# A fused four-layer kernel on one core: the third layer's per-batch weights stored in PSUM's order

## The chip, the cores and the metric

The kernel runs on one core of one Trainium2 chip. The metric is the device time of one execution in microseconds. One execution of it was also taken by the hardware profiler; its span, from the first to the last instruction, is a little shorter than the device time.

## What is computed

The input `x` has 128 batches of 32 tokens of 128 features in fp32; `cond_8` has 8 numbers for each batch. Four residual layers follow one another (L0 to L3; they are called the first to the fourth layer here, and the code numbers them 0 to 3):

```
x = x + L0(x, cond)   # mixture of 8 experts, top 2 of each batch, gelu MLP 128->512->128, plus a shared expert
x = x + L1(x, cond)   # x W_base^T + b + 2 * sum_e cond[b,e] (x A_e^T) B_e^T      (rank 16 adapters)
x = x + L2(x, cond)   # below
x = x + L3(x, cond)   # the expert argmax(cond[b]): silu MLP 128->256->128 with biases
```

The change lies in the third layer:

```
masked_w = weight * mask[None]                    # [8, 128 outputs o, 128 inputs t]
w_bot    = einsum('bg,got->bot', y, masked_w)     # one 128 x 128 matrix for each of the 128 batches
out      = einsum('bnt,bot->bno', x, w_bot) + bias
```

So each batch has weights of its own: 128 batches x 128 outputs x 128 inputs, 64 KB in each of the 128 partitions when the inputs lie on the partitions.

## The kernel before

Everything is written out by hand: each engine has its own instruction list, and semaphores order them. The activations are kept with features on the partitions (`residual`: feature, batch, token). Fp32 products in the first, second and fourth layer are made as sums of hi and lo parts (`split_product`, `both_products`; all their matmuls are recorded at line 1140 or 1211).

**Where the third layer's weights come from.** `gen` (PE, L1267) makes `w_bot` in 32 fills of one PSUM bank each. A fill holds 4 outputs (`OB`) times 128 batches, in that order: for each of its outputs, one small matmul (L1277, 48 rows, recorded as `cond_stack`, `w_stack`) gives a row of 128 batches. The fills go in pairs, one from each half of the rows of `w2_stack`. `gen_even` on ACT (L613) copies the even fill of a pair to SBUF, `gen_odd` on DVE (L1040) the odd one, so each engine makes 16 copies of 128 x 512. `GEN_STEP` (L252) says when: eleven pairs before the loop (L1302), two in its step -2, one in step -1 and two in step 0. The banks are six, used in turn; `gen` waits until both copies of the pair three before it are done.

In SBUF, `w_bot` is (batch, output): the 128 outputs of a batch are neighbours, and so a copy writes its elements 512 B apart.

**Where they are read.** `layer2(n)` (L1283, matmuls at L1290) does a group of 16 batches, eight groups in all: for each batch one fp32 matmul with the batch's `residual` (128 x 32) as the stationary and its `w_bot` (128 inputs x 128 outputs) as the moving operand. Four batches in a row write to four different quarters of the output's partitions. The result goes to a bank, DVE copies it to `tok` (L1022), PE turns it (L1299), DVE adds bias and residual (`x3_part`, L1029), and ACT places each batch in the slot of its expert (`place`, L595).

**The loop around it** (PE L1307, DVE L1047, ACT L619, POOL L462) runs the second and third layer as a pipeline over the eight groups. In a step g, PE turns the gathered rows of group g+2 (L1314), makes the adapter product of g+1 and the output of g (L1140), the fills of the step, turns the third layer's result of g-2 and does `layer2(g-1)`. DVE mixes the two gathered rows of group g+3 by their weights (`mix`, L1002 and L1004; group 0's mix is made ahead of the loop and group 1's first in step -2), makes `x1` (L1058), the scaled adapter product (L1064), the new residual (L1068), then the step's copies of `w_bot`. ACT and POOL make the hi and lo parts between them (L625, L631, L468, L472); POOL also issues the indirect DMAs that gather the first layer's results (L447), two for each group, and after the first six of them clears `x3_slots` by a memset (L459). The gathers wait for all stores of the first layer (`z_done`).

**What lies in the same memory.** `w_bot` begins at `A`. The fourth layer's up and gate biases (`b3`) lie in its first 16 KB, its scratch tiles from `A + 32768` on, its weights after its end. The SP queue loads `b3` (L389) after a wait for the last residual of the second layer (`l_x2`) and for two groups of `layer2` (`q_mm`, L388): in the old order the first 16 KB hold batches 0 to 31.

Of the kernel before, what the change touches and what calls it, by code (L numbers as in the profile page):

```python
# [39 lines left out]
P = 128  # L40
B, S, F = 128, 32, 128
E, I0, I3, R = 8, 512, 256, 16
TOPK, LAYERS = 2, 12
TB = P // S
# [5 lines left out]
NG = B // G  # L50
# [25 lines left out]
OB = 512 // B  # L76
# [35 lines left out]
def build(nc, consts_d, cond_d, xt_d, w0_d, w1_d, cond_er_d, b1_d, w2_d, mask_d, condt_d, b2_d, w3_d, b3_d, out_d):  # L112
# [5 lines left out]
    with ExitStack() as ctx:  # L118
# [3 lines left out]
        def sem(name):  # L122
            return ctx.enter_context(nc.semaphore(name))
# [5 lines left out]
        A = nc.sbuf_base - SIZE_ALL  # L129
# [5 lines left out]
        def at(name, offset, shape, dt=F32):  # L135
            return nc.alloc_sbuf_tensor_at(name, shape, dt, offset=offset)
# [5 lines left out]
        res = at("residual", RC, [P, B, S])  # L142
# [3 lines left out]
        h = at("hidden", RW + 4096, [P, 2, 512])  # L146
# [21 lines left out]
        b3l = at("b3_lo", RD + 17920, [P, E * B3 // P], F32R)  # L168


        wbot = at("w_bot", A, [P, B, F])
        wstk = at("w2_stack", RD, [64 + KY, F // 2, F], BF16)
        gath = at("gathered", A + 90112, [P, 3, TOPK, SC * F])
        hs = at("adapter_h", A + 102400, [P, 512])
# [57 lines left out]
        ps = ctx.enter_context(nc.psum_tensor("ps", [P, 8, 512], F32))  # L232

        def bank(n, width=512):
            return ps[:, n, 0:width]

        def gen_out(n):

            return F // 2 * (n % 2) + OB * (n // 2)
# [14 lines left out]
        def gen_bank(n):  # L254

            return 2 + n % 6 if n < 30 else 4 + n % 2
# [36 lines left out]
        gen_mm, gen_act, gen_dve = sem("gen_mm"), sem("gen_act"), sem("gen_dve")  # L293
# [6 lines left out]
        q_mm, q_tok, q_turn, q_x3g, q_x3 = (sem("l2_" + n) for n in ("mm", "tok", "turn", "x3_group", "x3"))  # L300
# [10 lines left out]
        def _(sp):  # L311
# [73 lines left out]
            up_gate = E * 2 * I3  # L385
            sp.wait_ge(l_x2, NG)
            sp.dma_start(b3d[:, :, :].rearrange("p a b -> p (a b)").bitcast(F32), rows[:, up_gate:]).then_inc(b3_rows, 16)
            sp.wait_ge(q_mm, NG // 4)  # L388
            sp.dma_start(b3[:, :, :].rearrange("p a b -> p (a b)").bitcast(F32), rows[:, :up_gate]).then_inc(b3_rows, 16)  # L389


# [8 lines left out]
        def _(pool):  # L400
# [23 lines left out]
            def bring(dst, src, table, i, used, ready):  # L424
                _, rows = nc.values_load_multi_w_load_instructions(
                    table[0:1, bass.ds(2 * TB * i, 2 * TB)], engines=POOL, min_val=0, max_val=B - 1,
                    skip_runtime_bounds_check_because="the table holds batches")
                for half in range(2):

                    pool.wait_ge(used, reusable(2 * i + half))  # L430
                    for q in range(TB):
                        last = pool.tensor_copy(dst[:, half, :, q, :],  # L432
                                                src[:, bass.ds(rows[TB * half + q], 1), :, :].rearrange("p a k s -> p (a k) s"))
                    last.then_inc(ready, 1)
# [63 lines left out]
        def _(act):  # L498
# [99 lines left out]
            def slots_of(n):  # L598
                _, slots = nc.values_load_multi_w_load_instructions(
                    slot3[0:1, n * G:(n + 1) * G], engines=ACTE, min_val=0, max_val=N3 - 1,  # L600
                    skip_runtime_bounds_check_because="the table holds slots")
                return slots
# [7 lines left out]
            def gen_even(fills):  # L610
                for n in fills:
                    act.wait_ge(gen_mm, n + 1)
                    act.copy(wbot[:, :, gen_out(n):gen_out(n) + OB].rearrange("p b o -> p o b"),  # L613
                             bank(gen_bank(n)).rearrange("p (o b) -> p o b", o=OB)).then_inc(gen_act, 1)

            gen_even(GEN_STEP[-3])


            for g in range(-2, NG + 2):  # L619
                if 0 <= g + 2 < NG:  # L620
                    n = g + 2
                    act.wait_ge(l_x1, n + 1)
                    if n >= 3:
                        act.wait_ge(l_o, n - 2)
                    act.copy(x1h[:, n % 3, :], x1[:, n % 3, :]).then_inc(l_x1h, 1)  # L625
                if 0 <= g + 1 < NG:
                    n = g + 1
                    act.wait_ge(l_hs, n + 1)
                    if n >= 2:
                        act.wait_ge(l_o, n - 1)  # L630
                    act.copy(hsh[:, n % 2, :], hs[:, :]).then_inc(l_hsh, 1)  # L631
                gen_even(GEN_STEP.get(g, ()))
                for e in W3_STEP.get(g, ()):
                    if e < E - 2:
                        if e >= 4:

                            act.wait_ge(l_turn, NG)
                        w3_hi_part(e)
                if g == 2:
                    act.wait_ge(x3_clear, 1)  # L640
                if g >= 2:
                    place(g - 2, slots_of(g - 2))
# [38 lines left out]
        def _(dve):  # L681
# [184 lines left out]
            for g in range(NG):  # L866
                for c in range(4):
# [5 lines left out]
                    n = 4 * g + c  # L873
# [105 lines left out]
            for i in range(PREP_FIRST, PREPARED):  # L979
                dve.wait_ge(z_free, reusable(i))  # L980
                for par in range(2):
                    tile(i, par)
                    n = 2 * (i - PREP_FIRST) + par
# [53 lines left out]
            def gen_odd(fills):  # L1037
                for n in fills:
                    dve.wait_ge(gen_mm, n + 2)
                    dve.tensor_copy(wbot[:, :, gen_out(n + 1):gen_out(n + 1) + OB].rearrange("p b o -> p o b"),  # L1040
                                    bank(gen_bank(n + 1)).rearrange("p (o b) -> p o b", o=OB)).then_inc(gen_dve, 1)

            gen_odd(GEN_STEP[-3])
            mix(0)


            for g in range(-2, NG + 2):  # L1047
                if g + 3 < NG:
                    mix(g + 3)
                if 0 <= g + 2 < NG:  # L1050
                    n = g + 2
# [7 lines left out]
                if 0 <= g + 1 < NG:  # L1059
                    n = g + 1  # L1060
# [5 lines left out]
                if 0 <= g < NG:  # L1066
                    dve.wait_ge(l_o, g + 1)
                    dve.scalar_tensor_tensor(out=cols(g), in0=grp(bank(2)), scalar=b1[:, 0:1], in1=grp(x1[:, g % 3, :]),  # L1068
                                             op0=ALU.add, op1=ALU.add).then_inc(l_x2, 1)
                gen_odd(GEN_STEP.get(g, ()))  # L1070
                if g > NG:
                    _, slots = nc.values_load_multi_w_load_instructions(
                        slot3[0:1, B - G // 2:B], engines=DVE, min_val=0, max_val=N3 - 1,
                        skip_runtime_bounds_check_because="the table holds slots")
                if g >= 2:
                    x3_part(g - 2)
                if g > NG:

                    dve.wait_ge(q_x3g, NG)
                    for j in range(G // 2, G):  # L1080
                        last = dve.tensor_copy(x3s[:, bass.ds(slots[j - G // 2], 1), :].rearrange("p a s -> p (a s)"),
                                               x3g[:, (NG - 1) % 3, j, :])
# [50 lines left out]
        def _(pe):  # L1133
# [149 lines left out]
            def layer2(n):  # L1283
                pe.wait_ge(l_x2, n + 1)
                if n >= 2:
                    pe.wait_ge(q_tok, n - 1)
                for j in range(G):
                    b = n * G + j
                    q = j % TB
                    last = pe.matmul(ps[q * S:(q + 1) * S, 4 + n % 2, j // TB * F:(j // TB + 1) * F], res[:, b, :], wbot[:, b, :],  # L1290
                                     start=True, stop=True)
                last.then_inc(q_mm, 1)

# [13 lines left out]
            for g in range(-2, NG + 2):  # L1307
                if g + 2 < NG:
                    n = g + 2
# [3 lines left out]
                    for s in range(SC):  # L1313
                        last = pe.transpose(bank(0)[:, s * P:(s + 1) * P], gath[:, n % 3, 0, s * F:(s + 1) * F], ident)  # L1314
                    last.then_inc(l_turn, 1)
                if 0 <= g + 1 < NG:
                    n = g + 1
# [20 lines left out]
                if 1 <= g <= NG:  # L1338
                    layer2(g - 1)
# [96 lines left out]
```

## Time and profile before

| | |
|---|---|
| median of 3 runs | 514.95 us |
| the runs | 512.21, 514.95, 520.93 us |
| profiled execution | 512.21 us, span 510.5 us |
| PE busy | 441.3 us, 86% of the span |
| DVE busy | 328.9 us, 64% |
| ACT busy | 251.6 us, 49% |
| POOL busy | 184.1 us, 36% |
| mean granted TensorE clock | 0.923 of full speed |

PE is the matmul engine (TensorE), PEld its loading of stationary operands, DVE the vector engine, ACT the scalar engine, POOL GpSimd, SP the engine that issues most DMAs. Busy shares are means over the whole span; the stages differ much. The first layer fills the time up to about 321 us, the second and third run from there to about 393, the fourth after that.

### The profile page before, as it was taken

To read this page: it belongs to the slowest core of one execution; us is meant where nothing else is said; L and a number is where in the kernel's file an instruction comes from. 1 tells how busy PE (TensorE), PEld (TensorE's weight loads), DVE (VectorE), ACT (ScalarE), POOL (GpSimd) and SP (SyncE) were. 2 spreads that over 40 slices of the span, in tenths; PEclk is the share of its full clock that TensorE was granted. 3 is DMA by queue.
4 is the path that set the end of the run, shared out by engine and by line. 5 is a ranking of instruction groups with operands and counts; after the bars stand their busy time and mean duration, and the time that the engine had idled before them with its cause. 6 is when DMAs were issued, how large, how long until landed. Compare 5 with 4: busy or idle time off the path is not lost.

```text
span 510.5 us, 11030 instructions
## 1 busy us (share of the span) xinstructions
PE 441.3 (86%) x2571; PEld 345.8 (68%) x2572; DVE 328.9 (64%) x614; ACT 251.6 (49%) x618; POOL 184.1 (36%) x412
## 2 busy tenths in 40 slices
PE   3878679899999999999999895547984999999994
PEld 2656557668888888888888785335663666666662
DVE  4789977965565555655688552898988244455442
ACT  5545545545554555455554452845576244444441
POOL 0544433532222222222222220467873034444443
PEclk9888978999999999999999997757899589999997
DMA  8211231020000100001000382723330000000000
GB/s 293 97 62 62 68 115 64 1 74 22 21 21 21 31 21 21 21 21 30 21 21 21 85 116 40 238 57 99 82 125 5 2 21 26 26 26 26 21 26 26
DMA packets 20785, 27.71 MB, mean 54 GB/s; under 512 B 6492, under 2 KB 15964, under 8 KB 20670
## 3 DMA queue, kind: packets, MB, share of 16 engines
q1 hardware_dynamic: 18272, 20.82, 14.1%
q0 software_dynamic: 2496, 6.69, 4.2%
q8 instruction: 7, 0.11, 0.1%
q14 instruction: 10, 0.08, 0.1%
HBM read 19.59 MB, written 7.91 MB: 54 GB/s over the span
## 4 chain that ended last, share of the span: by engine, by line
PE 69%; DVE 19%; DMA 4%; issue 3%; POOL 2%; SPq 1%; ACT 1%; POOLq 0%; DVEq 0%; ACTq 0%
PE ps L1140 35%; PE ps L1211 16%; PE ps L1232 6%; DVE hidden_lo L855 4%; PE ps L1349 3%; PE ps L1353 3%; DVE w_bot L1040 3%; PE ps L1360 3%; DMA layer_slots<-tile_out 3%; DVE hidden L851 2%; PE ps L1366 2%; DVE x L1058 1%; DMA b<-in_b_layer 1%; POOL x_lo L468 1%; DVE gathered L1002 1%
## 5 line engine op out<-in xcount | busy, mean ns | idle before, releaser
L1140 PE MATMUL ps<-expert_weights,tile_x 128*128 x420 | 110.2, 398 | 4.6 <-issue 2.6
L432 POOL CAST tile_x<-x_hi_lo 128x64 fp32r x280 | 54.2, 233 | 149.3 <-PE ps L1140 143.2
L904 DVE TENSOR_TENSOR hidden<-gelu_out,ps 128x512 f32<-128x512 f32 x70 | 48.1, 688 | 63.6 <-PE ps L1140 51.3
L1140 PEld LDWEIGHTS ps<-expert_weights,tile_x 128*128 128x128 f32 x420 | 74.2, 188 | 20.7 <-issue 8.6
L1211 PE MATMUL ps<-expert_weights,hidden_hi 128*128 x280 | 76.6, 306 | 0.0
L1211 PE MATMUL ps<-expert_weights,hidden_lo 128*128 x280 | 70.5, 284 | 0.0
L1140 PE MATMUL ps<-x_hi_lo,shared_weights 128*128 (+1 forms) x192 | 58.4, 448 | 9.0 <-DVE x_hi_lo L700 7.9
L566 ACT CAST hidden_hi<-ps 128x512 fp32r<-128x512 f32 x70 | 41.1, 588 | 46.0 <-PE ps L1232 46.0
L560 ACT ACTIVATE gelu_out<-ps 128x512 f32<-128x512 f32 x70 | 42.0, 600 | 39.4 <-PE ps L1140 39.4
L908 DVE TENSOR_TENSOR hidden_lo<-ps,hidden_hi 128x512 fp32r<-128x512 f32 x70 | 48.4, 692 | 17.5 <-ACT hidden_hi L566 17.4
L1140 PEld LDWEIGHTS ps<-x_hi_lo,shared_weights 128*128 128x128 f32 x192 | 41.6, 218 | 19.4 <-DVE shared_weights L695 7.6
L1211 PEld LDWEIGHTS ps<-expert_weights,hidden_hi 128*128 128x128 f32 x280 | 53.9, 193 | 0.2 <-issue 0.2
L1211 PEld LDWEIGHTS ps<-expert_weights,hidden_lo 128*128 128x128 f32 x280 | 54.0, 193 | 0.0
L1099 DVE TENSOR_TENSOR hidden<-silu_out,ps 128x256 f32<-128x256 f32 x38 | 16.0, 422 | 54.8 <-ACT silu_out L651 54.8
L1232 PE MATMUL ps<-constants,hidden 128*128 128x128 f32 x280 | 42.8, 276 | 5.7 <-DVE hidden L904 5.7
L1232 PEld LDWEIGHTS ps<-constants,hidden 128*128 128x128 f32 x280 | 35.3, 142 | 15.1 <-DVE hidden L904 6.1
L414 POOL TENSOR_TENSOR expert_weights<-weight_stage,expert_weights 128x1536 f32 x8 | 29.1, 3632 | 43.4 <-ACT expert_weights L535 43.4
L486 POOL DMA_INDIRECT out<-tile_out,out_row_of_store x38 | 37.2, 979 | 18.6 <-SPq L395 8.5
L1140 PE MATMUL ps<-hidden_hi,shared_weights 128*128 128x512 f32 x64 | 28.9, 451 | 16.0 <-DVE hidden_lo L855 16.0
L651 ACT ACTIVATE silu_out<-ps 128x256 f32<-128x256 f32 x38 | 14.7, 386 | 54.0 <-PE ps L1353 54.0
L524 ACT ACTIVATE gelu_out<-ps 128x512 f32<-128x512 f32 x32 | 19.1, 597 | 35.2 <-PE ps L1140 35.1
L1140 PE MATMUL ps<-w_hi_lo,tile_x 128*128 x114 | 35.6, 424 | 0.0
(183 smaller groups left out, 777.5 us busy)
## 6 DMA issues: line engine op xcount, KB each, us to landing
weight_stage<-in_w_layer SPq DMA_DIRECT2D x8, 768.0 KB, 4.4
layer_slots<-tile_out SPq DMA_DIRECT2D x70, 64.0 KB, 1.5
w_hi_lo<-in_w_layer SPq DMA_DIRECT2D x6, 384.0 KB, 4.0
x_raw<-in_x_feature SPq DMA_DIRECT2D x4, 512.0 KB, 6.1
layer_weight_parts<-w_parts SPq DMA_DIRECT2D x3, 256.0 KB, 3.4
w_stack<-layer_weight_parts SPq DMA_DIRECT2D x2, 384.0 KB
w_raw<-in_w_layer SPq DMA_DIRECT2D x2, 384.0 KB, 5.1
out<-tile_out,out_row_of_store POOLq DMA_INDIRECT x38, 2.2
```

The costliest lines, as they stand in the source:

```text
L414: pool.tensor_tensor(wx[:, bass.ds(e, 1), 1, :].rearrange("p a n -> p (a n)"), stage[:, 1 - half, :], wx[:, bass.ds(e, 1), 0, :].rearrange ...
L432: last = pool.tensor_copy(dst[:, half, :, q, :], src[:, bass.ds(rows[TB * half + q], 1), :, :].rearrange("p a k s -> p (a k) s"))
L486: pool.indirect_dma_start(out_d.rearrange("b s f -> (b s) f"), bass.IndirectOffsetOnAxis(ap=row_now[:, k:k + 1], axis=0), osb[:, k, :], No ...
L524: act.activation(gt[:, c % 2, :], bank(2 * (c % 2)), ACT.Gelu_apprx_tanh).then_inc(sh_gelu, 1)
L560: act.activation(gt[:, par, :], bank(2 * par), ACT.Gelu_apprx_tanh).then_inc(m_gelu, 1)
L566: act.copy(hh[:, par, :], bank(4 + par)).then_inc(m_hi, 1)
L855: dve.tensor_tensor(hl[:, c % 2, :], h[:, c % 2, :], hh[:, c % 2, :].bitcast(F32), ALU.subtract).then_inc(sh_lo, 1)
L904: dve.tensor_tensor(h[:, par, :], gt[:, par, :], bank(2 * par + 1), ALU.mult).then_inc(m_mul, 1)
L908: dve.tensor_tensor(hl[:, par, :], bank(4 + par), hh[:, par, :].bitcast(F32), ALU.subtract).then_inc(m_lo, 1)
L1140: last = pe.matmul(out, w[a], m[b], start=start and n == 0, stop=stop and n == 2)
L1211: last = pe.matmul(halves, v[:, c * P:(c + 1) * P], down, start=start and c == 0 and n == 0, stop=last_stop and c == inner // P - 1 and n ...
L1232: last = pe.transpose(bank(4 + par)[:, c * P:(c + 1) * P], h[:, par, c * P:(c + 1) * P], ident)
```

## The change

`w_bot` gets the shape (batch half, output, batch in the half). A copy from a bank now writes, in each half, 4 outputs x 64 batches that are neighbours in SBUF: two runs of 256 elements. The matmuls read a batch's 128 outputs with a step of 64 elements (256 B). Since the first 32 KB now hold batches 0 to 63, the load of `b3` waits for four groups of `layer2` in place of two.

```diff
-        wbot = at("w_bot", A, [P, B, F])
+        wbot = at("w_bot", A, [P, 2, F, B // 2])
...
-            sp.wait_ge(q_mm, NG // 4)
+            sp.wait_ge(q_mm, NG // 2)
             sp.dma_start(b3[:, :, :].rearrange("p a b -> p (a b)").bitcast(F32), rows[:, :up_gate]).then_inc(b3_rows, 16)
...
-                    act.copy(wbot[:, :, gen_out(n):gen_out(n) + OB].rearrange("p b o -> p o b"),
-                             bank(gen_bank(n)).rearrange("p (o b) -> p o b", o=OB)).then_inc(gen_act, 1)
+                    act.copy(wbot[:, :, gen_out(n):gen_out(n) + OB, :],
+                             bank(gen_bank(n)).rearrange("p (o h b) -> p h o b", o=OB, h=2)).then_inc(gen_act, 1)
...
-                    dve.tensor_copy(wbot[:, :, gen_out(n + 1):gen_out(n + 1) + OB].rearrange("p b o -> p o b"),
-                                    bank(gen_bank(n + 1)).rearrange("p (o b) -> p o b", o=OB)).then_inc(gen_dve, 1)
+                    dve.tensor_copy(wbot[:, :, gen_out(n + 1):gen_out(n + 1) + OB, :],
+                                    bank(gen_bank(n + 1)).rearrange("p (o h b) -> p h o b", o=OB, h=2)).then_inc(gen_dve, 1)
...
-                    last = pe.matmul(ps[q * S:(q + 1) * S, 4 + n % 2, j // TB * F:(j // TB + 1) * F], res[:, b, :], wbot[:, b, :],
+                    last = pe.matmul(ps[q * S:(q + 1) * S, 4 + n % 2, j // TB * F:(j // TB + 1) * F], res[:, b, :], wbot[:, b // (B // 2), :, b % (B // 2)],
                                      start=True, stop=True)
```

## Rows read from the trace of the kernel before

**Rows 1.** The page's chain that ended last: shares of the span by engine and line.
```profile
PE 69%; DVE 19%; DMA 4%; issue 3%; POOL 2%; SPq 1%; ACT 1%; POOLq 0%; DVEq 0%; ACTq 0%
PE ps L1140 35%; PE ps L1211 16%; PE ps L1232 6%; DVE hidden_lo L855 4%; PE ps L1349 3%; PE ps L1353 3%; DVE w_bot L1040 3%; PE ps L1360 3%; DMA layer_slots<-tile_out 3%; DVE hidden L851 2%; PE ps L1366 2%; DVE x L1058 1%; DMA b<-in_b_layer 1%; POOL x_lo L468 1%; DVE gathered L1002 1%
```

**Rows 2.** Stretches: us; PE, PEld, DVE, ACT, POOL busy; clock, DMA share, GB/s.
```profile
321.50:333.00 11.50, 5.08 (x88) 3.07 (x88) 11.00 (x13) 11.49 (x13) 7.52 (x7) 0.71 0.83 272
333.00:352.00 19.00, 13.11 (x74) 9.17 (x75) 17.05 (x19) 8.43 (x11) 13.02 (x11) 0.55 0.23 64
352.00:391.00 39.00, 30.48 (x360) 22.82 (x358) 36.46 (x48) 24.96 (x126) 25.85 (x21) 0.96 0.27 83
```

**Rows 3.** Chain of waits, 321 to 400 us: start, us, what.
```profile
322.12 10.72 DVE w_bot L1040 x11
332.83 3.22 DVE gathered L1002
...
338.10 1.05 DVE x L1058
...
350.68 2.14 DVE w_bot L1040 x2
...
387.88 1.06 PE ps L1290 x32
```

**Rows 4.** Instructions on tile `w_bot`: durations min/median/max in ns, first and last start.
```profile
L1290 PE MATMUL ps<-w_bot,residual x256: 272/273/297, 353.0 to 388.6; 128*32 128x128 f32 x128
L1040 DVE COPY w_bot<-ps x16: 1111/1160/1236, 322.1 to 351.6; 128x512 f32<-128x512 f32 x16
L613 ACT COPY w_bot<-ps x16: 1089/1150/1376, 322.7 to 351.0; 128x512 f32<-128x512 f32 x16
```

**Rows 5.** Lines L1022 and L566, as rows 4: copies from PSUM to contiguous SBUF.
```profile
L1022 DVE COPY layer_tokens<-ps x8: 669/690/729, 356.4 to 389.0; 128x512 f32<-128x512 f32 x8
...
L566 ACT CAST hidden_hi<-ps x70: 586/588/589, 112.6 to 318.3; 128x512 fp32r<-128x512 f32 x70
```

**Rows 6.** Tile `gathered`: group 0's second gather, then group 1's, each with its landing.
```profile
L447 POOL DMA_INDIRECT gathered<-layer_slots,gather_rows x1: 958/958/958, 325.4 to 325.4; - x1
...
DMA to landing us min/median/max: 5.4/5.4/5.4
...
L447 POOL DMA_INDIRECT gathered<-layer_slots,gather_rows x1: 956/956/956, 327.9 to 327.9; - x1
...
DMA to landing us min/median/max: 4.2/4.2/4.2
```

**Rows 7.** Timeline of POOL and DVE, 320 to 345 us, and all mixes (L1002).
```profile
331.37 4.39 POOL L459 MEMSET x_slots<- 128x5120 f32 x1
...
332.62 3.42 DVE L1002 TENSOR_SCALAR gathered<-gathered,gather_weights 128x512 f32<-128x512 f32 x1
336.08 0.75 DVE L1004 SCALAR_TENSOR_TENSOR gathered<-gathered,gather_weights 128x512 f32<-128x512 f32 x1
...
L1002 DVE TENSOR_SCALAR gathered<-gathered,gather_weights x8: 453/482/3422, 332.6 to 370.5; 128x512 f32<-128x512 f32 x8
```

**Rows 8.** Timeline of DVE, 341 to 354 us; in brackets the idle time and its releaser.
```profile
346.14 0.59 DVE L1002 TENSOR_SCALAR gathered<-gathered,gather_weights 128x512 f32<-128x512 f32 x1 [1.30 <-DMA gathered<-layer_slots,gather_rows]
```

**Rows 9.** Timeline of PE, 358 to 392 us, and DVE's last copy from a block.
```profile
368.54 0.50 PE L1140 MATMUL ps<-x_hi,w_hi_lo 128*128 128x512 f32 x1 [0.94 <-POOL x_lo L468]
...
371.28 1.08 PE L1290 MATMUL ps<-w_bot,residual 128*32 128x128 f32 x32
...
379.17 0.50 PE L1140 MATMUL ps<-x_hi,w_hi_lo 128*128 128x512 f32 x1 [0.54 <-POOL x_lo L468]
...
381.38 0.60 PE L1299 MATMUL ps<-constants,layer_tokens 128*128 128x128 f32 x4
...
382.92 0.50 PE L1140 MATMUL ps<-x_hi,w_hi_lo 128*128 128x512 f32 x1
...
388.95 0.69 DVE L1022 COPY layer_tokens<-ps 128x512 f32<-128x512 f32 x1 [0.29 <-PE ps L1290]
```

**Rows 10.** Timeline of SP, 380 to 391 us.
```profile
386.36 0.25 SPq L389 DMA_DIRECT2D b_up_gate<-layer_bias_split  x1
```

## The prediction, made before the change was run

> **What bounds the kernel now.** I began with the engines and the chain that ended last [rows 1]. TensorE holds 69% of that chain, most of it in the two expert layers, which the change doesn't touch; the line to notice is the vector engine's copy into `w_bot` (L1040) with 3%, some 15 us. The table of stretches [rows 2] says where it lies: from 321.5 to 333 us, where the third layer's per-batch weights are made, the vector and scalar engines are busy without a gap and TensorE less than half the time; from 333 to 352 and from 352 to 391, where the second and third layer are pipelined, the vector engine is still at 90% or more. The chain cut to 321 to 400 us [rows 3] gives the order of work: eleven copies in 10.72 us, then a 3.22 us mix of the gathered rows, the first turn and `x1`, two copies, and at 350.68 two copies more. Only at the end of the stretch (387.88) does a block of the matmuls that read `w_bot` stand in the chain. So there are two places for the change: the copies, which are on the chain, and the matmuls that read what they leave, which mostly are not.
>
> **The copies.** They are not altered in number: 16 on each engine, of 512 elements per partition. Before, each element goes 512 B from the last; after, a copy writes two runs of 256 neighbours. Strided, one takes 1160 ns on the vector engine and 1150 ns on the scalar engine [rows 4]. The same shape from PSUM into contiguous SBUF takes 690 ns (L1022) and, as a cast, 588 ns (L566) [rows 5]. I take the latter as the new durations: input and element count agree, and the short hops in the new PSUM reading (runs of 64) are far from a hop at each element. Back to back the strided copies come every (10.72 - 1.16)/10 = 0.96 us, so 0.20 us of each is covered by the next. With a cover of 0.06 to 0.20 us a contiguous one comes every 0.49 to 0.63 us; I take 0.55. Saved per copy: 0.33 to 0.47, taken as 0.41 us. The scalar engine, being the quicker of the two, doesn't bind. TensorE doesn't either: it is busy less than half of that stretch at the present pace [rows 2], and runs up to three pairs of banks ahead of the copies.
>
> **First stretch.** Eleven copies end at 322.12 + 10 x 0.55 + 0.69 = 328.3 us in place of 332.84. But those 4.5 us are not gained: what is late next is a DMA and then GpSimd. The second gather of group 0 is issued at 325.39 and lands 5.4 us later, at 330.8 [rows 6]; it comes from GpSimd's queue, which waits for the first layer's stores and not for the copies. So the mix of group 0 (L1002) starts at about 330.85. At 331.37 GpSimd begins its 4.39 us memset of `x_slots` [rows 7]. In the trace of before, the mix fell into it and took 3422 ns in place of the 482 ns of its fellows, ending 0.28 us after the memset [rows 7]; whatever it shares with GpSimd, it was held until then. Now it runs ahead of the memset by half a microsecond. Group 1's mix doesn't: its second gather is issued at 327.91 and lands 4.2 us later, at 332.1, inside the memset. It will be the one that is held until 336.04, and since the vector engine takes it ahead of group 0's `x1`, that `x1` (L1058) can start at 336.04 + 0.05 + 0.66 = 336.75 in place of 338.10. **Gain 1.35 us**; with the memset pushed back by the mix 0.85, and nothing if the mix loses the race.
>
> **The copies inside the loop.** Two come after `x1` of group 0, one in the next step, two at 350.68. The first three are worth 3 x 0.41 = 1.2 us of vector time, but the chain passes through `x1_hi`, GpSimd's gathers and its `x_lo` there, and the mix at 346.14 waited 1.30 us for a gather [rows 8]; I let 0.35 us of the 1.2 through. The two at 350.68 stand straight in the chain [rows 3] and carry 2 x 0.41 = 0.8 us into a vector engine that is 36.46 us busy in the next 39 [rows 2]. Nothing later takes this back as long as the matmuls keep pace.
>
> **The matmuls that read with a step.** 128 of them, each recorded twice, in eight blocks of 32 records; a block takes 1.08 us and each record 273 ns [rows 4, 9]. Four of them run side by side: four full-width transposes of the same 128 columns take 0.60 us, so one is worth (0.60 - 0.273)/3 = 0.109 us, and 32 in a row would be 3.5 us. Before, columns are neighbours; after, they are 256 B apart. No row shows TensorE reading a moving operand so. Bounds: nothing below, as the columns are as many and neighbours are the least that can be asked; above, by the nearest row, the vector engine, to which a hop at every element costs 470 ns in 512 elements, 0.92 ns each. Put on 128 columns that is 118 ns, which takes a record's share from 0.109 to 0.227 us, and a block from 1.08 to about 2.0. I take nothing: TensorE spends 0.109 us / 128 = 0.85 ns on a column, nearly the 0.92 ns of a hop, so a hop that runs beside the column's own work is all but covered; the upper end holds if it is added. At the upper end the first four blocks hide it: before the next product TensorE sat idle 0.94 us at 368.54 [rows 9]. The last four don't: the idle time is 0.54 at 379.17 and none at 382.92, and behind the last block the vector engine was already waiting [rows 9]. At 0.95 us more per block that is 0.4 + 3 x 0.95 = 3.3 us.
>
> The Trainium skill speaks against this edit. Its page Advanced Engine Details and Errata (section SBUF Cachelines) has it that an access which goes to another 16-byte line each time pays a penalty, and that two hits on a line are needed to hide the memory's delay; the new step leaves one hit per line. The vector engine's copies agree with that; for TensorE no run here shows it, and the sum by that rule is the second rival's.
>
> **The wait on the SP queue.** The load of `b3_up_gate` now waits for four blocks in place of two. It is issued at 386.36 behind a wait for the last `x2` [rows 10], while the fourth block ended at 371.28 + 1.08 = 372.36 [rows 9]. Cost nothing: that last `x2` hides it, with 14 us to spare, and behind it on that queue stand only the credits for the last layer's output. Were the cover gone, the bias, and with it the next layer's first product, would be late by as much as the fourth block ended after the last `x2`.
>
> **Sum.** 1.35 + 0.35 + 0.8 = 2.5 us off a profiled time of 512.21 (span 510.5 and 1.7 around it): 509.7. Bounds 0.85 and 3.7 for the copies, 0 and 3.3 for the matmuls. The profiled run is the lowest of the three shown; their median, 514.95, is 2.7 above it, and I expect a median to lie as far above again: 512.4.
>
> **The rivals** (times against 512.21).
> 1. The mix loses the race: the gather lands after 331.37, and 4.5 us of free vector time end in the same memset. The margin is 0.5 us, and the landings of two neighbouring gathers differ by 1.2 us [rows 6]. Only the copies at 350.68 and a little more count: -0.85, 511.4.
> 2. The hop is added to each column, and the step about doubles those blocks: -2.5 + 3.3 = +0.8, 513.0. For it stands the vector engine's price for a hop; against it that a column has 0.85 ns anyway.
> 3. **Slower**: the four matmuls side by side now share a line or a bank and are served one after the other. A block goes from 1.08 to 3.5 + 0.2 = 3.7 us, 2.6 more; eight make 21, of which the idle gaps hide about 4.4 (0.95 in each of the first four blocks and 0.54 once). -2.5 + 16.4 = +13.9, 526.1. It is slower than before from 0.9 us per block, and beyond 2% from 2.2. For it: four neighbouring batches lie in the same 16 bytes. Against: before, the four also read one address pattern at the same time at no visible cost.
> 4. Both mixes get ahead of the memset: group 1's would end near 333.3 in place of 338.0, and 4.7 + 0.35 + 0.8 make -5.9, 506.3. It needs a landing 0.8 us sooner, or a later memset.
> 5. The copies don't get quicker, because something else than the step made them slow: 512.2. Two engines with the same 1.15 us speak against it, since contiguous they differ.
>
> **How the numbers follow.** Forecast 0.60, rivals 0.14, 0.13, 0.08, 0.02 and 0.03. A difference under 2% (10 us) can't be told from none here. Faster by more would need several mechanisms at once: 0.02. Slower by more is the third rival: 0.08. The rest, 0.90. The range takes in the forecast at its best (512.2 - 3.7 = 508.5, less a little), rivals 1, 2 and 5 with the median's 2.7 (515.7), and, since the three runs shown reach 520.93, part of that scatter above: 508 to 519.
>
> **What would show it.** L1040 at about 690 ns and L613 near 590; eleven copies ending near 328; group 0's L1002 short and group 1's long; L1290's blocks still 1.08 us. A block of 2 us or more, with idle vector time ahead of L1022, makes the matmul term wrong; a long L1002 of group 0 the race; L1040 over 1 us the whole premise.

## The result, and the profile after

The changed kernel takes 537.95 us (median of 12 runs, 532.28 to 546.51), the kernel before 514.88 beside it (12 runs, 508.45 to 535.07): a ratio of **1.0487** with the interval 1.0431 to 1.0543. It is slower, above the whole predicted range. Its profiled execution has 534.62 us and a span of 532.9, with a mean granted clock of 0.926 against 0.923.

Totals of single executions also move with the clock that the fourth layer happens to be granted, as the windows in the part on the experiments show. So a **stage** is compared below: from the start of the first generating matmul (L1277) to the fourth layer's first product (L1349). It took 73.12 us before and 95.48 after, **22.36 us more**. The span grew by 22.4: the stage's 22.36, 1.9 behind it, less 1.85 by which it began earlier, in work that the change doesn't touch.

Instructions on tile `w_bot` of the kernel after, with the columns of [rows 4]:

```profile
L1290 PE MATMUL ps<-w_bot,residual x256: 395/607/862, 351.0 to 408.8; 128*32 128x128 f32 x128
L1040 DVE COPY w_bot<-ps x16: 672/682/692, 320.3 to 349.3; 128x512 f32<-128x512 f32 x16
L613 ACT COPY w_bot<-ps x16: 567/590/660, 320.9 to 348.6; 128x512 f32<-128x512 f32 x16
```

The copies are what the prediction made them, 682 and 590 ns. The matmuls aren't: a record takes 607 ns in place of 273. The timeline of DVE and POOL around the eleven copies shows where the copies' gain went (start, us, engine; in brackets the idle time and its releaser):

```profile
320.27 6.67 DVE L1040 COPY w_bot<-ps 128x512 f32<-128x512 f32 x11 [0.50 <-PE ps L1277]
...
329.20 5.00 DVE L1002 TENSOR_SCALAR gathered<-gathered,gather_weights 128x512 f32<-128x512 f32 x1 [2.25 <-DMA gathered<-layer_slots,gather_rows]
329.54 4.38 POOL L459 MEMSET x_slots<- 128x5120 f32 x1
...
336.25 1.06 DVE L1058 TENSOR_TENSOR x<-ps,residual 128x512 f32<-128x512 f32 x1
```

Eleven copies end 6.67 us after the first start; [rows 3] had 10.72. Then DVE is idle for 2.25 us, until the gather lands, and the mix takes 5.00 us, though it began 0.34 us ahead of the memset. Both end within 0.3 us of each other, as in [rows 7], and `x1` starts 16.42 us after the first generating matmul in both kernels. None of the 4 us is left in this kernel.

The timelines of the blocks of the third layer's matmuls, with every engine, show the loss. The first two blocks of the kernel after, and the sixth:

```profile
350.98 3.57 PE L1290 MATMUL ps<-w_bot,residual 128*32 128x128 f32 x32
351.04 3.96 DVE L1058 TENSOR_TENSOR x<-ps,residual 128x512 f32<-128x512 f32 x1
...
361.14 3.68 DVE L1064 TENSOR_TENSOR adapter_h<-ps,cond_er 128x512 f32<-128x512 f32 x1
361.27 3.76 PE L1290 MATMUL ps<-w_bot,residual 128*32 128x128 f32 x32
361.27 3.73 ACT L625 CAST x_hi<-x 128x512 fp32r<-128x512 f32 x1 [4.28 <-DVE x L1058]
...
393.44 4.29 DVE L1068 SCALAR_TENSOR_TENSOR residual<-ps,b,x 128x512 f32<-128x512 f32 x1 [0.43 <-PE ps L1140]
393.56 3.94 ACT L606 CAST w_hi_lo<-w_hi_lo 128x768 fp32r<-128x768 f32 x1
393.76 3.57 PE L1290 MATMUL ps<-w_bot,residual 128*32 128x128 f32 x32
393.95 4.07 POOL L472 TENSOR_TENSOR adapter_lo<-adapter_h,adapter_hi 128x512 fp32r<-128x512 f32 x1
```

A block takes 3.48 to 3.80 us in place of 1.08 [rows 9]. And most instructions that DVE, ACT or POOL have under way in a block last until about its end: `x1` in 3.96 us where its line usually has 1.07, the cast L625 in 3.73 in place of 0.62, L606 in 3.94 in place of 0.83, L472 in 4.07 in place of 1.28. Not all are held to the end: ACT's placements (L595, usually 0.21 us) take up to 1.95 within the last two blocks, and its cast L625 in the fifth takes 2.26 and ends 1.6 us ahead of the block. On DVE one instruction per block is held: 3.96, 3.68, 4.19, 3.69, 4.11, 4.29, 4.38 and 3.67 us, 32.0 together, where their lines usually take 7.9. That is 24 us of vector time.

Windows over the part of the stage from the first of these blocks to the last, before and then after (us; PE, PEld, DVE, ACT, POOL busy; clock, DMA share, GB/s):

```profile
352.90:389.00 36.10, 28.92 (x352) 21.89 (x351) 33.56 (x44) 23.14 (x113) 24.63 (x19) 0.95 0.30 90
```

```profile
350.90:410.00 59.10, 49.27 (x352) 34.36 (x351) 57.05 (x43) 37.57 (x114) 29.89 (x20) 0.94 0.18 55
```

With nearly the same instructions this part is 23.0 us longer, and DVE is busy 23.5 us more: it was at 93% and is at 97%, so what it loses, the stage loses. The granted clock is the same, at 0.95 and 0.94. The chain that ended last, cut to this stretch of the kernel after, goes through the held instructions, not through L1290. In the later blocks the time in which DVE is held stands there as "issue", time for which the chain names no wait:

```profile
351.04 3.96 DVE x L1058
...
361.24 3.58 DVE adapter_h L1064
...
368.58 4.21 DVE x L1058
...
393.91 3.63 issue
...
399.97 3.60 issue
```

The page's shares of the whole chain, to be read against [rows 1]:

```profile
PE 65%; DVE 20%; issue 6%; DMA 5%; POOL 2%; ACT 1%; SPq 1%; DVEq 0%; POOLq 0%; ACTq 0%
```

The copies into `w_bot` had 3% there and are no longer among the lines that it lists, and still DVE has 20% in place of 19%, while "issue" went from 3% to 6%: the held time has gone into both. The shares alone would not have shown what happened. The bias load behind the longer wait is issued at

```profile
404.38 0.24 SPq L389 DMA_DIRECT2D b_up_gate<-layer_bias_split  x1
```

while the fourth block had ended at 377.59 + 3.56 = 381.15: as predicted, the last `x2` hides that wait, now with 23 us to spare.

### The profile page after: what moved, and what is told of

It is laid out like the page before. It is cut to its first block, busy times and chain, and to the rows that moved or that the text cites. A ratio compares the mean times of both kernels' runs of the same rounds, so it can differ in the third digit from the quotient of the medians.

```text
span 532.9 us, 11030 instructions
## 1 busy us (share of the span) xinstructions
PE 459.9 (86%) x2571; PEld 356.8 (67%) x2572; DVE 348.6 (65%) x614; ACT 257.6 (48%) x618; POOL 188.7 (35%) x412
## 4 chain that ended last, share of the span: by engine, by line
PE 65%; DVE 20%; issue 6%; DMA 5%; POOL 2%; ACT 1%; SPq 1%; DVEq 0%; POOLq 0%; ACTq 0%
PE ps L1140 32%; PE ps L1211 15%; PE ps L1232 6%; DVE hidden_lo L855 4%; PE ps L1349 3%; PE ps L1353 3%; PE ps L1360 3%; DMA layer_slots<-tile_out 3%; DVE x L1058 2%; DVE hidden L851 2%; PE ps L1366 2%; DVE gathered L1002 1%; DMA gathered<-layer_slots,gather_rows 1%; DMA b<-in_b_layer 1%; POOL x_lo L468 1%
## 5 line engine op out<-in xcount | busy, mean ns | idle before, releaser
L1140 PE MATMUL ps<-x_hi_lo,shared_weights 128*128 (+1 forms) x192 | 56.4, 436 | 9.4 <-DVE x_hi_lo L700 8.3
L566 ACT CAST hidden_hi<-ps 128x512 fp32r<-128x512 f32 x70 | 41.1, 587 | 46.1 <-PE ps L1232 46.1
L1140 PEld LDWEIGHTS ps<-x_hi_lo,shared_weights 128*128 128x128 f32 x192 | 40.3, 211 | 19.2 <-DVE shared_weights L695 7.9
```

Source lines behind the costliest of these rows:

```text
L566: act.copy(hh[:, par, :], bank(4 + par)).then_inc(m_hi, 1)
L1140: last = pe.matmul(out, w[a], m[b], start=start and n == 0, stop=stop and n == 2)
```

## Experiments

Fifteen kernels were run. A stage time belongs to one traced execution; it is used because the totals scatter. These windows (columns as above) are the fourth layer of the kernel before and of the first experiment, the same 494 matmuls under a granted clock of 0.90 and 0.74:

```profile
393.00:510.00 117.00, 108.09 (x494) 72.73 (x494) 50.44 (x157) 46.96 (x158) 44.01 (x75) 0.90 0.06 22
```

```profile
392.00:529.00 137.00, 129.66 (x494) 86.81 (x494) 49.41 (x152) 45.74 (x150) 44.11 (x75) 0.74 0.05 18
```

| kernel | stage, us | against before | a block of L1290, us | start to `x1`, us |
|---|---|---|---|---|
| before | 73.12 | | 1.08 | 16.42 |
| after | 95.48 | +22.36 | 3.48 to 3.80 | 16.42 |
| copies only | 72.06 | -1.06 | 1.08 | 16.43 |
| step only | 97.67 | +24.55 | 3.54 | 16.42 |
| one quarter, neighbours | 85.11 | +11.99 | 3.68 | 16.41 |
| one quarter, step 256 B | 112.41 | +39.29 | 7.10 | 16.43 |
| 256 B, streams 64 B apart | 75.00 | +1.88 | 1.93 | 16.42 |
| 256 B, streams 16 B apart | 75.01 | +1.89 | 1.93 | 16.43 |
| step 240 B | 75.04 | +1.92 | 2.05 | 16.44 |
| step 128 B | 77.81 | +4.69 | 2.92 | 15.07 |
| step 64 B | 75.51 | +2.39 | 2.06 | 16.43 |
| step 16 B | 74.78 | +1.66 | 2.03 | 16.41 |
| step 8 B | 73.56 | +0.44 | 1.12 | 16.43 |
| batch order, PSUM stepped | 73.00 | -0.12 | 1.08 | 16.41 |
| the same, clear on ACT | 69.16 | -3.96 | 1.08 | 12.52 |
| before, clear on ACT | 71.52 | -1.60 | 1.08 | 13.51 |
| step 8 B, clear on ACT | 68.05 | -5.07 | 1.13 | 11.61 |

Each stage is one trace, and differences of a microsecond between them are not safe: copies alone, the step of 8 B and batch order have equally quick copies and blocks of 1.08 to 1.12 us, and stages from 72.06 to 73.56. The step of 128 B had its first `x1` 1.35 us sooner than its fellows (more in the part on why the prediction was wrong), so beside them its stage is better read as 79.2, an estimate.

### The two halves of the change

Copies only: the copies of after, and the matmuls read 128 neighbours, which are not the batch's own weights.

```diff
+        wflat = wbot[:, :, :, :].rearrange("p h o b -> p (h o b)").rearrange("p (b o) -> p b o", o=F)
-  res[:, b, :], wbot[:, b // (B // 2), :, b % (B // 2)],
+  res[:, b, :], wflat[:, b, :],
```

> The copies of the change alone: PSUM's order in memory, but the matmuls read 128 neighbours (so they read other elements than the batch's own). If the step in the matmuls is the whole loss: blocks of 1.08 us again, and the time 0 to 1.5 us under the kernel before (ratio 0.997 to 1.0), because the mix is still held by the memset. If the new copies or what they free cost something themselves (rival): above 1.005.

Step only: the copies of before, and the matmuls read the flat tensor with a step of 64 elements, again other elements than the batch's own. It also has the change's longer wait on the SP queue.

```diff
+        wstep = wbot[:, :, :].rearrange("p b o -> p (b o)").rearrange("p (h o b) -> p h o b", h=2, o=F)
-  res[:, b, :], wbot[:, b, :],
+  res[:, b, :], wstep[:, b // (B // 2), :, b % (B // 2)],
```

> The step alone: copies as before, matmuls reading 256 B apart (again other elements than the batch's own). If the step is the whole loss: blocks of 3.5 to 3.8 us, the instructions of the other engines that run during a block 2.5 us longer, and the time 20 to 24 us above the kernel before (ratio 1.04 to 1.047). If part of the loss is the copies' (rival): clearly less, under 1.03.

Tile `w_bot`, copies only and then step only:

```profile
L1291 PE MATMUL ps<-w_bot,residual x256: 272/273/298, 351.4 to 386.1; 128*32 128x128 f32 x128
L1041 DVE COPY w_bot<-ps x16: 669/677/691, 320.7 to 349.4; 128x512 f32<-128x512 f32 x16
```

```profile
L1291 PE MATMUL ps<-w_bot,residual x256: 419/622/890, 355.2 to 415.3; 128*32 128x128 f32 x128
L1041 DVE COPY w_bot<-ps x16: 1110/1158/1247, 324.3 to 353.8; 128x512 f32<-128x512 f32 x16
```

Copies only had 527.57 us (median of 4, 512.48 to 531.28) beside 519.94 of before (7 runs, 509.32 to 535.47), too wide a scatter to tell a microsecond; by its stage it gains 1.06 us. Step only had 544.54 (537.97 to 548.85), and its stage is 24.55 longer. The halves add up to 23.5, against 22.36 for the whole change. So the loss is the step's. The faster copies are worth little where they stand: 1.06 us here, 0.12 in batch order, and with the step of 8 B nothing, as that stage is 0.44 us longer.

### One stream, and four side by side

All four matmuls of a group of four write to the first quarter, so that they follow one another; three quarters of the output are left out. Once on the kernel before, once on after.

```diff
-  ps[q * S:(q + 1) * S, 4 + n % 2, j // TB * F:(j // TB + 1) * F],
+  ps[0:S, 4 + n % 2, j // TB * F:(j // TB + 1) * F],
```

> Kernel before, but all matmuls of a block write to the first quarter of the output's partitions, so that no two run side by side (the results of the other quarters are left out). Control for the next: a block of 32 x 0.109 + 0.2 = about 3.7 us, and the other engines' instructions of their usual length during it.

> The changed kernel with all matmuls of a block in the first quarter (the other quarters' results are left out). Theory one (stepped reads of all streams share one server, about one element per 0.87 ns): a single stream never asked for more, so the block stays at 3.6 to 3.8 us. Theory two (each stepped stream is about four times slower by itself): 12 to 14 us. Do the other engines still stop during the block? Theory one says yes if the server is full all the time, as in the changed kernel.

Timelines, neighbours first, then the step of 256 B:

```profile
373.21 3.68 PE L1290 MATMUL ps<-w_bot,residual 128*32 128x128 f32 x32
373.95 0.62 ACT L625 CAST x_hi<-x 128x512 fp32r<-128x512 f32 x1 [3.27 <-DVE x L1058]
374.44 1.18 DVE L1068 SCALAR_TENSOR_TENSOR residual<-ps,b,x 128x512 f32<-128x512 f32 x1
```

```profile
375.98 7.10 PE L1290 MATMUL ps<-w_bot,residual 128*32 128x128 f32 x32
376.34 1.19 DVE L1068 SCALAR_TENSOR_TENSOR residual<-ps,b,x 128x512 f32<-128x512 f32 x1
376.45 0.62 ACT L631 CAST adapter_hi<-adapter_h 128x512 fp32r<-128x512 f32 x1
376.55 1.30 POOL L468 TENSOR_TENSOR x_lo<-x,x_hi 128x512 fp32r<-128x512 f32 x1 [4.39 <-ACT x_hi L625]
```

One behind the other, 31 records and then a last one of 0.273 us make the 3.68 with neighbours, 0.110 us each; with the step the last has 0.393 us and the others (7.10 - 0.393)/31 = 0.216. **The hop adds about as much again**, 0.106 us for 128 columns or 0.83 ns for each, where the second rival's price was 0.118. But the others aren't stopped: L1068 takes 1.19 us inside the block and POOL's `x_lo` 1.30. One stepped stream costs time on TensorE and nothing elsewhere; what holds the other engines needs several side by side. Neither theory put down for this run, 3.6 to 3.8 us and 12 to 14, met the 7.10; and the four streams of the kernel after, with 3.48 to 3.80, still need only half of it.

### Which steps, and which neighbours

First on after's layout, with only the columns read changed (other elements than the batch's own): the four streams 64 B apart, then 16 B apart, each still with a step of 256 B; and a step of 240 B with neighbouring streams.

```diff
-  wbot[:, b // (B // 2), :, b % (B // 2)],
+  wbot[:, b // (B // 2), :, b % 4 * 16 + b % (B // 2) // 4],                             # 64 B apart
+  wbot[:, b // (B // 2), :, b % 4 * 4 + b % (B // 2) // 16 * 16 + b % 16 // 4],          # 16 B apart
+  wflat[:, (b // 64) * 8192 + b % 64:(b // 64) * 8192 + b % 64 + 127 * 60 + 1:60],   # 240 B
```

> The changed kernel, but the four matmuls that run side by side read columns 16 elements (64 B) apart in place of neighbours (so they read other batches' elements); step 256 B as before. Theory neighbours (four streams meet in the same 16 bytes and wait for each other): the block falls to 8 x 0.217 + 0.2 = about 1.9 us, and the other engines run freely. Theory common limit (hops of all streams share one server however far apart): 3.5 to 3.8 us, other engines stopped.

> The changed kernel (step 256 B) with the four matmuls side by side reading columns 4 elements (16 B) apart in place of neighbours (so they read other batches' elements); at 64 B apart the block was 1.93 us. Theory same line (they collide because they ask for the same 16 bytes): 1.9 to 2.0 us. Theory same 64 bytes (a coarser unit serves one at a time): 3.5 us, other engines stopped.

> The changed kernel with a step of 60 elements (240 B) in place of 64 (256 B) in the matmuls (so they read other elements). Theory power of two (all hops of a stream fall into one bank, and the four streams into the same): block 1.9 us or less. Theory neighbours or common limit: 3.5 to 3.8 us still.

Then whole, complete kernels with other steps: the layout (batch / r, output, r) with r = 2, 4, 16 and 32, so that a batch's outputs stand 8, 16, 64 and 128 B apart.

```diff
-  wbot = at("w_bot", A, [P, 2, F, B // 2])
+  wbot = at("w_bot", A, [P, B // r, F, r])
...
+  dve.tensor_copy(wbot[:, :, gen_out(n + 1):gen_out(n + 1) + OB, :], bank(gen_bank(n + 1)).rearrange("p (o h b) -> p h o b", o=OB, b=r))
...
+  wbot[:, b // r, :, b % r],
```

> Complete layout (batch/2, output, batch mod 2): the matmuls step 8 B, two elements of a stream in each 16 bytes. By the rule of two hits per line: block 1.08 us and ratio 0.995 to 1. If every step above one element costs: block 2 us or more, ratio over 1.005.

> Complete layout (batch/4, output, batch mod 4): the matmuls step 16 B, one element per 16 bytes, the copies write runs of 16 elements. Theory one hit per line (any hop to another 16 bytes costs): single streams at 0.217 again; with four neighbours a block of 3.5 us, ratio 1.04. Theory far hops (only steps over 16 B cost, or all four streams are served by one line): block 1.08 us, and the time that of the copies alone, ratio 0.995 to 1.

> Complete layout (batch/16, output, batch mod 16): step 64 B, neighbours side by side. Theory bank: four places to go to, streams a little apart in time meet less often: 2.0 us or a little above. Theory any power of two from 64 B on: 3.6 us.

> Complete layout (batch/32, output, batch mod 32): step 128 B, the four matmuls side by side read neighbours. Known so far, with neighbours: 16 B and 240 B give blocks of 2.0 us, 256 B gives 3.6 with the other engines stopped. Theory bank (the address bits below 256 B choose where a read is served, so a stream with a step of 128 B has two places to go to, and four streams in one line meet in them): a block between 2.0 and 3.6 us, or 3.6. Theory only 256 B: 2.0 us.

The first block of each in its PE timeline, one fence per kernel: steps of 8, 16, 64 and 128 B, then 256 B with streams 64 B and 16 B apart.

```profile
355.46 1.12 PE L1290 MATMUL ps<-w_bot,residual 128*32 128x128 f32 x32
```

```profile
350.67 2.03 PE L1290 MATMUL ps<-w_bot,residual 128*32 128x128 f32 x32
```

```profile
355.26 2.06 PE L1290 MATMUL ps<-w_bot,residual 128*32 128x128 f32 x32
```

```profile
348.64 2.92 PE L1290 MATMUL ps<-w_bot,residual 128*32 128x128 f32 x32
```

```profile
354.43 1.93 PE L1290 MATMUL ps<-w_bot,residual 128*32 128x128 f32 x32
```

```profile
354.18 1.93 PE L1290 MATMUL ps<-w_bot,residual 128*32 128x128 f32 x32
```

There are two effects, and the runs part them. **A step of 8 B is almost free** (1.12 us), **one of 16 B about doubles the block** (2.03), and 64 B (2.06) and 240 B (2.05) cost no more than that. Neither theory put down for 16 B, a block of 3.5 us or of 1.08, met this. In the stage it comes to 74.8 to 75.5 us, 1.2 to 3.5 above the kernels with quick copies and short blocks, of the order of the 3.3 that the prediction's upper bound gave. The Trainium skill, on its page Advanced Engine Details and Errata (section SBUF Cachelines), asks for two hits on a 16-byte line to hide the memory's delay; these rows agree, as 8 B gives two fp32 hits per line and 16 B one.

The second effect needs a step of 256 B, or in part 128 B (2.92), and streams next to one another. The same 256 B with the four streams 16 B apart, and so in four different 16-byte lines, gives 1.93 us. With the four in one line it gives 3.5 to 3.8 and holds DVE, ACT and POOL. At 240 B, again in neighbouring elements, the effect is gone as well. So it isn't the shared 16 bytes alone nor the 256 B alone, but both. An inference in line with these runs: the memory is served in units of 16 bytes whose pattern repeats every 256 B, so that four streams with that step, side by side, all ask one unit all the time: 32 x 128 = 4096 reads in about 3.5 us are 0.85 ns each, the pace of one column [rows 9]. For 128 B, with two units in turn, it gives only a lower bound, 1.7 us against 2.92 measured. No run shows the units themselves.

In total time, 8 B gives 514.18 us (10 runs; ratio 0.9983, interval 0.9914 to 1.0053), 16 B 521.19 (4 runs; 1.0132, 0.9879 to 1.0385). The kernels with one execution each had 517.62 us (streams 64 B apart), 517.37 (16 B apart), 516.78 (step 240 B), 512.11 (128 B), 534.67 (64 B), and 522.00 and 552.02 (one quarter, neighbours and stepped); they are read by their stages alone.

### Copies in batch order, and the memset

If the step must stay off TensorE's operand and off the SBUF side of the copies, it can go into PSUM: the generating matmul writes its row of batches with a step of `OB`, the copy is then contiguous within a batch's four outputs, and `w_bot` keeps its old order.

```diff
+  out = bank(gen_bank(n)).rearrange("p (b o) -> p b o", o=OB)[:, :, k]
...
+  dve.tensor_copy(wbot[:, :, gen_out(n + 1):gen_out(n + 1) + OB], bank(gen_bank(n + 1)).rearrange("p (b o) -> p b o", o=OB))
```

> Another way to quick copies: TensorE writes each fill with a step, so that the bank holds (batch, output), and the copies read it in order and write runs of 4 outputs, 512 B apart; layer 3's memory is as before and its matmuls read 128 neighbours. Theory memset (what the quick copies free is lost in the mix that is held by GpSimd's memset): copies near 0.68 us, blocks 1.08, ratio 0.996 to 1.0. If writing PSUM with a step slows the generating matmuls (rival): the first eleven pairs take as long as before or longer.

It keeps the mix held, so three kernels also take the memset from GpSimd: a copy of zeros on ACT, after the first eleven fills. It is put on the kernel just described, on before, and on the step of 8 B.

```diff
-  pool.memset(x3s[:, :, :], 0.0).then_inc(x3_clear, 1)
...
+  act.wait_ge(z_done, 16 * T0)
+  act.wait_ge(consts_done, 4)
+  act.copy(x3s[:, :, :].rearrange("p (a b) s -> p a (b s)", b=4), ident_r[:, P:2 * P].bitcast(F32)[:, None, :].to_broadcast([P, (N3 + 2 * TB) // 4, P])).then_inc(x3_clear, 1)
```

> The kernel of the run before in this call with the clearing of x_slots moved from GpSimd's memset to a copy of zeros on the scalar engine, behind its eleven copies. Theory memset: group 0's mix is short (0.5 us), the first x1 comes 3 to 4 us sooner against the start of the generating matmuls, ratio 0.990 to 0.995. If the mix was held by something else on GpSimd (the gathers' own issue, rival): it stays long or starts late, ratio as the run before.

> The kernel before with the clearing on the scalar engine alone. Theory memset: the mix is short here too, but the scalar engine ends its slow copies at 333.4 us and clears until about 338, so the first x1_hi waits for it: 0 to 2 us sooner, ratio 0.996 to 1.0. If the freed mix is worth its 3 us by itself: ratio 0.994 or less.

> The layout with pairs of batches (step 8 B, blocks of 1.12 us) with the clearing on the scalar engine. Theory memset: as the layout alone minus 3 to 4 us, ratio 0.990 to 0.995 and level with the kernel that orders PSUM by batch.

Timelines: batch order with the memset on GpSimd, the same with the clear on ACT, then before with the clear on ACT (in these two the mix has the line L1004, and `x1_hi` L627).

```profile
333.59 4.95 DVE L1002 TENSOR_SCALAR gathered<-gathered,gather_weights 128x512 f32<-128x512 f32 x1 [2.08 <-DMA gathered<-layer_slots,gather_rows]
333.88 4.38 POOL L459 MEMSET x_slots<- 128x5120 f32 x1
```

```profile
333.34 0.95 POOL L447 DMA_INDIRECT gathered<-layer_slots,gather_rows  x1 [0.30 <-issue]
333.67 0.48 DVE L1004 TENSOR_SCALAR gathered<-gathered,gather_weights 128x512 f32<-128x512 f32 x1 [1.78 <-DMA gathered<-layer_slots,gather_rows]
```

```profile
328.32 0.43 DVE L1004 TENSOR_SCALAR gathered<-gathered,gather_weights 128x512 f32<-128x512 f32 x1
328.79 4.54 ACT L618 COPY x_slots<-identity_zero_identity 128x5120 f32<-128x5120 f32 x1
...
333.15 0.68 ACT L627 CAST x_hi<-x 128x512 fp32r<-128x512 f32 x1
```

With the memset the mix takes 4.95 us, though it starts 0.29 us ahead of it. Without it the mix takes 0.48, while GpSimd issues a gather beside it: the memset held it, not the issue. `x1` then comes 3.9 us sooner (12.52 after the start), and nearly all of it reaches the end of the stage: -3.96 against -0.12 with the memset in place. On the kernel before the move gains only 1.60, since ACT, busy with the slower copies, clears from 328.79 to 333.33 and the first `x1_hi` starts behind that.

In batch order alone the kernel has 514.46 us beside 513.40 of before (10 runs; ratio 1.0024, 0.994 to 1.0108), no gain, as the copies alone gave hardly any. With the clear on ACT it has **507.18** (6 runs; ratio 0.9871, interval 0.9774 to 0.9968), the step of 8 B with the same clear 510.58 (12 runs; 0.9925, 0.9869 to 0.9982). Both intervals lie below 1, the gains below 2%, and the intervals overlap. That the first `x1` comes after 11.61 us in the latter and 12.52 in the former is not the layout's doing: group 1's second gather landed 10.32 and 11.31 us after the start. The clear alone has 508.08 (5 runs; 0.9894, 0.9781 to 1.0007), which reaches 1.

## Why the prediction was wrong

- **The copies** were right: 682 and 590 ns against 690 and 588 taken, and eleven in 6.67 us where 6.19 were forecast.
- **The first stretch, -1.35**, failed by its margin. Group 0's mix did start ahead of the memset, by 0.34 us where half a microsecond was forecast, but that didn't free it: it took 5.00 us. The step assumed that whoever starts first gets through. In seven experiments the mix started 0.25 to 0.63 us ahead, and it was held in each; in two more its gather landed only after the memset had begun, as the first rival had it. In one, with the step of 128 B, the gather landed sooner, 8.74 us after the first generating matmul in place of 9.34. There it started 0.94 us ahead and took 0.48, group 1's mix was held, and `x1` came 1.35 us sooner, the gain forecast. So the mechanism was there, the lead too small, and which lead a run gets hangs on the landing of a DMA. Step of 128 B, then streams 16 B apart, the longest lead that was held:

```profile
327.61 0.48 DVE L1002 TENSOR_SCALAR gathered<-gathered,gather_weights 128x512 f32<-128x512 f32 x1 [1.66 <-DMA gathered<-layer_slots,gather_rows]
...
328.55 4.38 POOL L459 MEMSET x_slots<- 128x5120 f32 x1
328.92 4.29 DVE L1002 TENSOR_SCALAR gathered<-gathered,gather_weights 128x512 f32<-128x512 f32 x1
```

```profile
332.07 5.29 DVE L1002 TENSOR_SCALAR gathered<-gathered,gather_weights 128x512 f32<-128x512 f32 x1 [1.97 <-DMA gathered<-layer_slots,gather_rows]
332.70 4.38 POOL L459 MEMSET x_slots<- 128x5120 f32 x1
```

- **The matmuls, taken as 0 with 3.3 above**, is the step that made the sum wrong by more than 20 us: against the copies alone the step cost 95.48 - 72.06 = 23.4. "A hop that runs beside the column's own work is all but covered" was the first error: the hop is added, 0.106 us on a record of 0.110. The vector engine's row gave the size, and the choice went to the wrong end of the bound. That part is the small one (2.9 us by the streams 64 B apart against the copies alone).
- The upper end itself was too low, since it priced one stream and TensorE alone. The **third rival** had the mechanism's place (four streams in one 16-byte line) and the block's length, 3.7 against 3.5 to 3.8 measured, and was given 0.08. Its argument against, that the four read one address pattern before at no visible cost, rested on reads that move on through all the lines together; at 256 B, by the inference above, they don't. That its length came out is in part luck: it took four streams in a row at the neighbours' pace, while stepped streams one behind the other took 7.10. Its time, 526.1, was still 8 us short of the profiled 534.62: it let idle TensorE time hide 4.4 us, and put the cost on TensorE, while the blocks hold DVE, which has hardly any idle time to give. The 24 us of vector time that the held instructions lost agree with the 23.4 of the step.
- **The wait on the SP queue** cost nothing, as said.

Second and third rival both had a part: the added hop in every kernel with a step of 16 B or more, the meeting in one line at 256 B with neighbouring streams. They had been given one chance each, as if one excluded the other, and neither foresaw what cost most, that the other engines are held.

## What to carry to other kernels

A layout change moves a stride from one reader to another, so price the new reader per element for its own stream, then ask what the streams beside it read at that moment: a step of two fp32 was almost free here, one of 16 B doubled the matmul, and one of 256 B, shared by four streams that read neighbouring elements, held the other engines too. When a stage is bound by one engine, look in the trace for that engine's instructions that grow in length, not only for those that wait. And before shortening work, find what is late next: 4 us of copies were worth 1 us or less until the memset behind them was moved.

## What the runs showed of the hardware

- Reads by TensorE can hold VectorE, ScalarE and GpSimd. In the kernel after, casts and sums of 0.6 to 1.3 us took 3.7 to 4.4 beside a block. The Trainium skill, on its page SBUF — State Buffer (section Who interferes with whom), names the port pair that VectorE and GpSimd share as the only place of contention; these rows differ, and the measurement decides. At a step of 128 B the others lose little, though the block is long. Step of 128 B, a DVE instruction in its timeline:

```profile
362.17 1.33 DVE L1068 SCALAR_TENSOR_TENSOR residual<-ps,b,x 128x512 f32<-128x512 f32 x1
```

- The same section has it, for VectorE's modes that use both of its port pairs, that the one that issues first holds the shared pair for its whole instruction. Here, by the recorded starts, a VectorE mix that began 0.25 to 0.63 us ahead of GpSimd's 4.38 us memset was held until the memset's end, and one that began 0.94 us ahead was not. At a lead of 0.63 its usual 0.48 us would have ended 0.15 us before the memset's recorded start, so the hold begins before that start. No run shows by how much, or whether the mix ran in such a mode.
- Matmuls that write PSUM with a step of 16 B are slower. The first 24 generating records took 0.84 us in the kernel after, the first fence, and 1.48 in batch order, the second; the copies, which were the slower side, still ended after 6.67 us.

```profile
319.83 0.84 PE L1277 MATMUL ps<-cond_stack,w_stack 48*128 48x128 bf16 x24 [0.68 <-DVE tile_out L913]
```

```profile
324.19 1.48 PE L1277 MATMUL ps<-cond_stack,w_stack 48*128 48x128 bf16 x24 [0.68 <-DVE tile_out L913]
```

- What stays open is why the other engines are held so long at 256 B and hardly at 128 B, and whether the 16-byte units are what the inference says.
